# TensorE's order in a softmax attention loop: scores, weighings and side units in another sequence

## The edit

`PE_ORDER` has the same first 18 letters, and another sequence behind them. Both have 128 S, 64 P and 45 X. Nothing else is edited. Counting runs of a like letter in the two strings gives this:

| runs | before | after |
|---|---|---|
| runs of S (alone / pairs / three or more) | 62 (9 / 42 / 11) | 91 (58 / 31 / 2) |
| runs of P (alone / two or more) | 52 (41 / 11) | 55 (47 / 8) |
| X, each alone | 45 | 45 |
| all runs | 159 | 191 |

```diff
 PE_ORDER = (
-    "SSSSSPXSSXPSSSXPPSXSSSPPSSPXSSSXPXSSSPXSSPPSSXSSXPXSSPSSPXSSXPSP"
-    "SSPSSPXSSPSSXPSSXSPPSSXSPSSXPSSSXPPSSXSSXPSXPSSXPSSSXPPSSSXP"
-    "SSPSPSSXPSSXPSSXPSSXSSPPSSXSSPPSXSSPSSXPSSPSSXPSXSSPSSPXSSP"
-    "SSPPSSSXPSSXPXSSSPPSXSSPXSSSXPSSXPSSPSSXPSSXPSSXPSSPPP"
+    "SSSSSPXSSXPSSSXPPSSXSPSPSSXSPXSSPXSSPSSXPSSXSPSXSPSXSPSXSPSSPSSX"
+    "PSSPPSXSSPSSXSPPSXSSPSXSPSSXSPSXSPSXSPSXSPSXSPPSXSSPSSXSPXSSPSPS"
+    "PSSXSPSXPSXSSPSXSSPPSSXSPSSPSXSPSSXSPSXSPSSPPSXSSPSXSPSSPSPSXSSP"
+    "SXSPSSXSPPSXSPSSXSPSXSPSSXSPSXSPSXSPSXSPSSPPP"
 )
```

## The program it belongs to

```python
xn = layernorm(x)                                    # x: 2 x 2048 x 256, float32
q = einsum('bse,oe->bso', xn, wq) + bq
qh = kh = vh = q.reshape(16, 2, 2048, 16)            # 16 heads by a plain reshape: 128 rows of x are one head's 2048 places
attn = softmax(einsum('hbqd,hbkd->hbqk', qh, kh) / 16)
s = einsum('bse,oe->bso', einsum('hbqk,hbkd->hbqd', attn, vh).reshape(2, 2048, 256), wu) + bu
h = layernorm(xn) * gamma + beta
y = silu(h @ dequant(fc1_q) + b1)                    # 256 -> 1024
z = y @ dequant(fc2_q) + b2                          # 1024 -> 256
out = x + s * silu(xn + 0.5 * z)
```

## Where the time went without the edit

| | |
|---|---|
| time, median of 3 runs | 168.26 us (167.66 to 168.26) |
| the profiled execution's own time | 167.88 us |
| its span on the slowest core (4) | 166.3 us (164.2 to 166.3 over the cores) |
| TensorE busy | 156.0 us, 94% of the span |
| ScalarE busy | 141.8 us, 85% of the span |
| 128 exponentials on ScalarE | 132.3 us busy |
| 512 matmul records of weighings | 66.2 us busy |
| 256 matmul records of scores | 49.3 us busy |

### Profiler output for the unedited kernel

The page is one execution under the profiler, slowest core; times in us unless marked ns, Lnnn a source line. Parts: engine busy times, 40 slices in busy tenths (PEclk is TensorE's granted clock), DMA queues, the critical chain, the costliest instruction groups (busy, mean ns, idle before and its releaser), DMA issues.

```text
span 166.3 us, 3197 instructions; the slowest of 8 cores (164.2 to 166.3 us)
## 1 busy us (share of the span) xinstructions
PE 156.0 (94%) x969; PEld 63.1 (38%) x969; DVE 74.2 (45%) x165; ACT 141.8 (85%) x150; POOL 34.8 (21%) x48
## 2 busy tenths in 40 slices
PE   6898899999999999999999999999999999999880
PEld 6476443243334232433233244333233333233170
DVE  0555868645343845153544842131314343313291
ACT  3135969999999999999999999999999989999610
POOL 6023404457000404041534040013000000000240
PEclk9999999999999999999999999999999999999996
DMA  7519910599999999910000000000000000000022
GB/s 90 185 43 198 366 44 0 90 109 122 121 109 109 126 116 113 119 15 4 0 0 0 6 0 0 0 4 0 0 0 4 2 0 0 4 0 0 2 67 69
DMA packets 9461, 9.30 MB, mean 56 GB/s; under 512 B 1121, under 2 KB 8674, under 8 KB 9186
## 3 DMA queue, kind: packets, MB, share of 16 engines
q1 hardware_dynamic: 9440, 9.07, 38.8%
q10 hardware_dynamic: 2, 0.00, 0.0%
HBM read 3.83 MB, written 0.52 MB: 26 GB/s over the span
## 4 chain that ended last, share of the span: by engine, by line
PE 87%; issue 4%; DVE 3%; ACT 3%; DVEq 0%; POOL 0%; ACTq 0%; POOLq 0%
PE accs L1227 36%; PE scores L1187 25%; PE accs L1169 6%; PE accs L1179 6%; PE accs L1076 2%; PE scores L1052 2%; ACT ring L593 2%; PE accs L1156 1%; PE accs L1063 1%; PE accs L1245 1%; PE scores L1076 1%; PE scores L1094 1%; DVE q_rows L656 1%; PE scores L1082 1%; PE accs L1046 1%
## 5 line engine op out<-in xcount | busy, mean ns | idle before, releaser
L593 ACT ACTIVATE ring<-scores,shift 128x1024 f32<-128x1024 f32 x128 | 132.3, 1124 | 5.4 <-PE scores L1187 4.7
L1227 PE MATMUL accs<-ring,values 128*32 128x512 f32 x512 | 66.2, 602 | 1.4 <-DVE q_rows L656 0.7
L1187 PE MATMUL scores<-queries,keys 64*128 64x512 f32 x256 | 49.3, 452 | 0.8 <-DVE keys L747 0.3
L1187 PEld LDWEIGHTS scores<-queries,keys 64*128 64x128 f32 x256 | 21.7, 184 | 45.4 <-issue 44.6
L834 DVE SCALAR_TENSOR_TENSOR u_half<-accs,s_eighth,u_half 128x512 f32<-128x512 f32 x14 | 10.5, 751 | 28.6 <-PE accs L1179 28.6
L1227 PEld LDWEIGHTS accs<-ring,values 128*32 128x32 f32 x512 | 11.3, 108 | 25.0 <-issue 24.8
L510 POOL TENSOR_SCALAR y_hi<-y_sb 128x512 fp32r<-128x512 f32 x8 | 5.0, 621 | 56.6 <-DVE y_sb L823 56.6
L814 DVE SCALAR_TENSOR_TENSOR y_pre<-accs,cols,y_pre 128x512 f32<-128x512 f32 x8 | 6.0, 752 | 12.6 <-PE accs L1169 12.6
L810 DVE TENSOR_SCALAR y_pre<-accs,cols 128x512 f32<-128x512 f32 x8 | 6.5, 808 | 9.1 <-PE accs L1169 9.1
L512 POOL TENSOR_TENSOR y_lo<-y_sb,y_hi 128x512 fp32r<-128x512 f32 x8 | 10.3, 1286 | 1.2
L521 POOL TENSOR_TENSOR xn<-hT,hn 128x256 f32<-128x256 f32 x2 | 1.5, 728 | 43.1 <-DVE hn L840 43.1
(11 more groups left out here) (119 smaller groups left out, 116.2 us busy)
## 6 DMA issues: line engine op xcount, KB each, us to landing
w_int<-fc_q SPq DMA_DIRECT2D x2, 1024.0 KB, 9.0
keys<-q_hi SPq DMA_DIRECT2D x12, 128.0 KB, 8.1
keys<-q_lo SPq DMA_DIRECT2D x12, 128.0 KB, 8.5
queries<-q_hi SPq DMA_DIRECT2D x12, 64.0 KB, 8.0
queries<-q_lo SPq DMA_DIRECT2D x12, 64.0 KB, 8.6
out_cols<-xn SPq DMA_DIRECT2D x4, 128.0 KB, 2.6
xT<-x_cols SPq DMA_DIRECT2D x1, 384.0 KB, 6.5
x_in<-x_rows SPq DMA_DIRECT2D x1, 384.0 KB, 7.0
```

The costliest lines, as they stand in the source:

```text
L593: act.activation(ring[:, n % RING, :], score_ps[n % SCORE_SLOTS], ACT.Exp, bias=0.0 if again else shift[:, g:g + 1], scale=SCALE).then_inc ...
L1187: mm = pe.matmul(target[:, b * QT:(b + 1) * QT], keys[half, g, c, :], queries[half, g, 4 * h:4 * h + 4, :].rearrange("p c n -> p (c n)"), ...
L1227: mm = pe.matmul(acc_ps[g % 2][q * VW:(q + 1) * VW, :], values[:, g, c, :], ring[:, (2 * t + q // 2) % RING, q % 2 * QT:(q % 2 + 1) * QT], ...
```

## Measured

The edit cost 0.9% of the run time.

The new order takes 169.46 us (median of 4 runs, 169.28 to 169.92) against 168.09 us for the old one (4 runs, 167.66 to 168.26): 1.009 times the time, 95% interval 1.0060 to 1.0119, or 1.0 to 2.0 us more. Slower was forecast, and by 5.2 us; the time lies inside the range of 168.5 to 176.0 us, but the rise is about a quarter of the one forecast. The profiled execution took 169.28 us, and its span on the slowest core (4) is 167.7 us. All times here are of executions in the faster of the chip's two states; one execution in the experiments, of 192.22 us with four cores at a clock of 0.84 to 0.85, is left out of its median.

The account below looks back on a forecast made before the run. TensorE's own time was taken to set the pace from about 28 to 156 us. Extra runs add 5.8 + 0.4, some 6.2 us, taken as 5.2 since part may vanish in waits: 168.3 + 5.2 = 173.5 us, range 168.5 to 176.0.

Parts of the forecast that it names:

- runs of scores and weighings carry a fixed part: On TensorE, each run of scores pays about 0.2 us once, each run of weighings 0.13 us: some 6.2 us added.
- TensorE had no gap to put the turns in: From about 28 to 156 us TensorE waits under a microsecond in all, so 5.2 of 6.2 us added lengthen the kernel.
- The other side named in the forecast: Evener supply of scores removes most of ScalarE's 2.4 us of waits: about 166.3 us; chance of faster by over 0.5%: 0.15.

## Review

### Why the time rose, and by less than forecast

**The main cause.** The new order makes TensorE turn from one kind of work to another 32 times more, and each further run of scores costs it 0.19 us. In the loop, from where the orders part to the end of the last weighing, the unhindered lengths of TensorE's runs add up to 131.4 us where they were 125.3: that is its work, and the rest is waiting, read from runs that take longer than usual. In the old order TensorE waited 5.6 us in the loop, in the new one 2.0 us. So 6.1 us of added work replaced 3.6 us of waiting, and the loop grew by 2.5 us, from 130.9 to 133.4, on every core. Behind the loop the end came 0.46 us sooner. That leaves 2.0 us by the two profiles; the medians rose by 1.4 us, within an interval of 1.0 to 2.0.

**That runs of scores and weighings carry a fixed part was right, and so was its size.** The forecast priced 29 more runs of scores at 0.2 us and 3 more runs of weighings at 0.13 us, 6.2 us in all. The work rose by 6.1 us. With 36 side units moved out of the runs of scores the work fell by 7.0 us, 0.19 us for each. The Trainium skill, on the page "TensorEngine Tiling (Array Packing)", section "Key Properties", says that a change of tiling mode drains TensorE. Scores (64x128), weighings (128x32) and side units (128x128) are three shapes here, and the trace agrees in so far as a first score takes 0.43 us and a second one 0.24. A drain for another shape is not all of it: where a score starts late in a run, the next unit follows it after 0.43 us in place of 0.33, so 0.10 of the 0.19 us comes back without a change of shape. No run here separates the causes of the rest.

**The step that failed: that TensorE had no gap to put the turns in.** The forecast read this from the list of waits, where TensorE waited under a microsecond, and from the chain of waits, where nearly every piece was TensorE's, and gave 1.0 us of the 6.2 us back for waits. The runs showed 3.6 us there, out of 5.6 us that TensorE waited in the old order. What hides them is the busy time. The old order's window by engine (length, then busy time of PE, PEld, DVE, ACT, POOL):

```profile
28.00:157.00 129.00, 127.09 (x822) 44.83 (x824) 54.55 (x103) 125.78 (x128) 24.08 (x27) 1.00 0.38 38
```

TensorE is "busy" for 127.1 of 129.0 us, and yet the distances between starts hold 5.6 us of waiting, as a matmul's recorded end reaches into the wait of the next. The Trainium skill, on the page "Perfetto Trace Analysis", in its opening lines, warns that matmul busy time is a bad metric for judging how close a kernel is to its roofline, the best that the chip would allow, as matmuls are pipelined; the trace agrees with these numbers. The waits should have been read from the lengths of runs: an unhindered pair of scores takes 0.66 us, and the old order has pairs of up to 1.14.

**What the waits were for.** The largest part of the old order's, 2.2 us, lies inside runs of scores: eight times the second or third score waits for the exponential that frees its slot, and starts 0.14 to 0.15 us after that exponential's end. The new order has none of this, as its scores stand alone or in pairs with other work between. A side unit or a weighing between two scores is taken where TensorE would have stood. The proof is the new order with its side units moved behind the runs of scores: 7.0 us less work, 5.5 us more waits, and 169.06 us where the new order took 169.46 us, as the loop is 1.4 us shorter and the part behind it longer. With exponentials of 896 columns in place of 1,024 the same move is worth 4.9 us of the loop and 4.0 us of time (165.05 against 169.08 us).

**Two further ideas that did not hold.** That all of the waits were ScalarE's doing: with the shorter exponentials the old order lost 2.0 us of its 5.6, and took 165.77 us where about 163 was expected; 1.8 us of the rest stood ahead of side units, most of which start 0.15 us after a VectorE operation. That turns are always half paid by waits: 29 side units moved into runs of scores in the old order took the kernel to 172.48 us, 4.6 more. Those side units then came before VectorE was ready, so that waits ahead of them rose from 1.7 to 3.3 us, and two scores behind them waited 0.7 us for exponentials. The new order has 1.4 us of waits ahead of side units, no more than the old, so VectorE's lateness is not why it is slower.

**The other side named in the forecast** was that an evener supply of scores would spare ScalarE most of its 2.4 us of waits and make the kernel faster. Between 28 and 157 us ScalarE waits 3.0 us for scores in the new order, and 1.0 us for VectorE.

**The end.** From the last weighing to VectorE's last output operation it takes 4.67 us before and 4.21 us after, on each of the eight cores to 0.01 us. The forecast had no term for it.

The 0.6 us between the profiles' sum (2.0 us) and the medians (1.4 us) lie outside the loop. On the slowest core the new order's profile reaches the loop 0.27 us sooner, and the time from VectorE's last operation to the end of the span is 3.31 us where it was 3.69; with these the sum is 1.4 us, as the spans have it (166.3 and 167.7 us). What sets these two pieces stays open, as nothing was tried on them. Both differ between the cores of one execution by more: before the change the cores reach the loop between 25.45 and 27.10 us, and the last piece takes 2.98 to 4.08 us.

### What to carry to other kernels

Where two engines are both nearly full, price an added cost on one against the waits it already holds, and read those from the distances between starts, in groups of the same shape, not from busy shares or a list of waits: a 0.66 us pair that sometimes takes 1.14 us holds a wait. An order with fewer turns is worth having only as far as buffers allow runs of that length; here a third score in a row finds its slot taken. And moving a unit earlier can have a second price: it may come before the engine that feeds it is ready.

### What the runs showed of the hardware

The 0.46 us at the end are read as those of one VectorE operation that stands still while GpSimd works. The timeline of before, and then that of after:

```profile
159.22 1.03 DVE L864 TENSOR_TENSOR attn<-acc_T,rden 128x128 f32<-128x128 f32 x2
159.31 0.78 POOL L524 TENSOR_TENSOR xn<-xn,xT 128x256 f32<-128x256 f32 x1
```

```profile
160.56 0.73 POOL L524 TENSOR_TENSOR xn<-xn,xT 128x256 f32<-128x256 f32 x1
...
161.46 0.49 DVE L864 TENSOR_TENSOR attn<-acc_T,rden 128x128 f32<-128x128 f32 x2
```

The two halves of line 864 take 0.49 us where GpSimd is done before they start, and 1.03 us where GpSimd's operation starts 0.09 us after the first half; the second half then ends 0.16 us after GpSimd's does. That is so on all eight cores of each profile. The new order with its side units moved behind the runs of scores has GpSimd's start at the same 0.09 us, the 1.03 us and the later end again. Where GpSimd started 0.2 us after the first half (in the old order with shorter exponentials), VectorE's two took 0.49 us and GpSimd's 0.89 in place of 0.73. The Trainium skill, on the page "SBUF — State Buffer", section "SBUF: two separate sides", says that a VectorE operation with two SBUF inputs and a GpSimd operation that reads SBUF take a shared pair of ports as an exclusive lock, whichever starts first. The durations agree in that one of the two is held up each time; which one came first the recorded starts do not always show, as in the last case GpSimd's lies 0.015 us ahead of VectorE's second half. No run here moved GpSimd's operation alone, so the link is read from the traces and not tested.
